# Down products of a feed-forward: from split three-pass and plain mixed to all plain fp32, at the end of the step

## The edit

The down products of all six units become plain fp32 products of `hm` with the unsplit w2, behind all up products; the high and low parts and their semaphores go, as do the buffers for them. In VectorE's order `multiply(5)` stands ahead of `shift_new(0)`. In the packed weights, the unsplit w2 (384 columns) takes the place of its former partial copy of 256 columns in the part that is loaded as it is, and leaves the part that is split into high and low, so that each of the four pieces of a layer's weight split is a quarter of 2,218 columns in place of a quarter of 2,602.

```diff
 FFN_PACK = offsets([("wq", 512), ("wk", 512), ("wv", 512), ("w1", 2 * HID),
-                    ("w2", 3 * P), ("wo", 512), ("b1", 6), ("ln_g", 1), ("ln_b", 1), ("b2", 1),
-                    ("qs", 1), ("ks", 1), ("w2_tail", 2 * P)])
-FFN_CUT = FFN_PACK["w2"][1]
+                    ("wo", 512), ("b1", 6), ("ln_g", 1), ("ln_b", 1), ("b2", 1),
+                    ("qs", 1), ("ks", 1), ("w2", 3 * P)])
+FFN_CUT = FFN_PACK["w1"][1]
...
-                def down_high(u):
...
-                def down_low(u):
...
                 def plain_down(u):
                     s, c = units[u]
                     m, out = HB[c], ps[:, NORMED[s], W:2 * W]
                     pe.wait_ge(hid.sem, hid.at(u + 1))
-                    last = pe.matmul(out, lhsT=w2_tail[0:m, (c - 1) * P:c * P], rhs=hm[0:m, u, :], start=False,
+                    last = pe.matmul(out, lhsT=w2[0:m, c * P:(c + 1) * P], rhs=hm[0:m, u, :], start=(c == 0),
                                      stop=(c == C - 1))
...
                 up_product(3)
-                down_high(0)
                 up_product(4)
-                down_low(0)
-                down_high(1)
                 up_product(5)
-                down_high(3)
-                down_low(1)
-                down_high(2)
-                down_low(2)
+                plain_down(0)
+                plain_down(1)
+                plain_down(2)
+                plain_down(3)
                 plain_down(4)
-                down_low(3)
                 plain_down(5)
                 keep_busy(pr, pe, PROJ, 4)
...
                 gelu_gate(1)
-                high_part(0)
                 gelu_gate(2)
                 gelu_gate(3)
-                high_part(2)
                 gelu_gate(4)
...
-                low_part(0)
-                low_part(1)
-                low_part(2)
-                low_part(3)
...
                 multiply(1)
-                high_part(1)
                 multiply(2)
                 multiply(3)
-                high_part(3)
                 multiply(4)
+                multiply(5)
                 if layer == 0:
                     shift_new(0)
-                multiply(5)
-                if layer == 0:
                     shift_new(1)
                 else:
                     finish(0)
                     finish(1)
```

More of the change, by code:

```diff
@@ L63 @@
 ROT_RING = 3
-HIGHS_BY = {"act": [0, 2], "dve": [1, 3]}
 LN_EPS = 1e-5
@@ L1523, in sb @@
             return pr.sb(name, shape, dt, ctx)
-        C, TAIL, W = len(HB), 2 * len(HB) - 2, T // 2
+        C, W = len(HB), T // 2
         self.XS = sb("shifted", [P, T])
@@ L1541, in __init__ @@
         self.hm = sb("hm", [P, 2 * C, W])
-        self.hh, self.hl = sb("fhh", [P, TAIL, W], F32R), sb("fhl", [P, TAIL, W], F32R)
         self.padded = pr.step("f_padded", 2)
@@ L1624, in layer_phase @@
     units = [(s, c) for s in range(HALVES) for c in range(C)]
-    TAIL = len(units) - 2
     W = T // HALVES
@@ L1631, in layer_phase @@
         qf, kn, kf, cr, cq, V, mx, nb, sm, rsm = b.qf, b.kn, b.kf, b.cr, b.cq, b.V, b.mx, b.nb, b.sm, b.rsm
-        Pr, PT, oT, xh, xl, hm, hh, hl = b.Pr, b.PT, b.oT, b.xh, b.xl, b.hm, b.hh, b.hl
+        Pr, PT, oT, xh, xl, hm = b.Pr, b.PT, b.oT, b.xh, b.xl, b.hm
         fsq, rs, h2, xc = rot_a[:, 0, :], rot_a[:, 1, :], rot_b[:, 0, :], rot_b[:, 1, :]
         base, gg = sq[:, 0, :], kn[:, 0:C, :].rearrange("p c (s w) -> p (c s) w", w=W)
-        b1, b2, ln_g, ln_b, w2_tail = part("b1"), part("b2"), part("ln_g"), part("ln_b"), part("w2_tail")
-        (w1h, w1l), (w2h, w2l) = both("w1"), both("w2")
+        b1, b2, ln_g, ln_b, w2 = part("b1"), part("b2"), part("ln_g"), part("ln_b"), part("w2")
+        w1h, w1l = both("w1")
         front_high = pr.step("f_shifted_b", HALVES)
@@ L1686, in layer_phase @@
         hid = pr.step("hidden", HALVES * C)
-        hha = pr.step("hidden_high", len(HIGHS_BY["act"]))
-        hhb = pr.step("g_high_by_dve", len(HIGHS_BY["dve"]))
-        hlow = pr.step("hidden_low", TAIL)
         dn = pr.step("down", HALVES)
@@ L1738, in heads_copied @@
             wait_copied(engine, HEADS_BY, o, oca, ocb)
-        def high_made(engine, u):
-            wait_copied(engine, HIGHS_BY, u, hha, hhb)
         def three_passes(pe, out, w, x, start, stop):
@@ L2131, in gelu_gate @@
                                    bias=b1[0:m, C + c:C + c + 1]).then_inc(gelu.sem, 1)
[L2133 to L2137, removed]
                 for s in range(HALVES):
@@ L2223, in half_sum @@
                         pool.tensor_tensor(base, base, X[:, :], ALU.add).then_inc(base_built.sem, 1)
[L2225 to L2230, removed]
                 if split is not None:
@@ L2390, in multiply @@
                                              in1=gg[0:m, u, :], op0=ALU.add, op1=ALU.mult).then_inc(hid.sem, 1)
[L2392 to L2396, removed]
                 def finish(s):
@@ L2515, in layer_phase @@
                      ptb, pv, oca, ocb, wod, x1d, g_shifted, g_shifted_b, cent, g_squared, var, root, inv, scaled, high,
-                     low, up, gelu, hid, hha, hhb, hlow, dn, fin):
+                     low, up, gelu, hid, dn, fin):
             step.end()
@@ L2824 @@
             "wq": wq[:, order], "wk": wk[:, order], "wv": wv, "wo": tiles(np, w["wo"], PAIRS),
-            "w1": w["w1"], "w2": tiles(np, w["w2"], 3), "b1": b1, "ln_g": w["ln_g"][:, None],
+            "w1": w["w1"], "b1": b1, "ln_g": w["ln_g"][:, None],
             "ln_b": w["ln_b"][:, None], "b2": w["b2"][:, None], "qs": twice(w["q_scale"]), "ks": twice(w["k_scale"]),
-            "w2_tail": tiles(np, w["w2"], 3)[:, 1:]})
+            "w2": tiles(np, w["w2"], 3)})
     c = {k[len("L1_attn_"):]: v for k, v in a.items() if k.startswith("L1_attn_")}
```

## The program it belongs to

```python
HID = int(DIM * 4 * 2 / 3)          # 341, with DIM = 128
def _layer(x, wqkv, qs, ksc, wo, lg, lb, w1, b1, w2, b2):
    ...                             # local attention
    x = x + o @ wo
    h = shift_token(x)              # upper half of the channels, one token later
    mu = h.mean(-1, keepdims=True)
    var = h.var(-1, keepdims=True)
    h = (h - mu) / jnp.sqrt(var + 1e-05) * lg + lb
    h = h @ w1 + b1
    a, g = jnp.split(h, 2, axis=-1)
    h = a * jax.nn.gelu(g, approximate=False)
    x = x + h @ w2 + b2
    return x
```

## Where the time went without the edit

| what | value |
|---|---|
| time, median of 3 | 636.56 us (634.55 to 636.75) |
| the profiled execution's own time | 635.07 us |
| its span, slowest of 8 cores | 633.1 us (cores 627.5 to 633.1) |
| granted TensorE clock, by core | 0.981 to 0.995 |
| busy share PE, DVE, ACT, POOL | 91%, 80%, 68%, 57% |
| ScalarE's copy to the high part (L2137) | x8 in the four layers, median 418 ns |
| VectorE's copy to the high part (L2396) | x8, median 351 ns |
| GpSimd's subtraction for the low part (L2229) | x16, median 761 ns |
| plain down products (L1960) | x8, two matmul records each |

### One profiled run, no edit

The page is one execution under the profiler, slowest core; times in us unless marked ns, Lnnn a source line. Parts: engine busy times, 40 slices in busy tenths (PEclk is TensorE's granted clock), DMA queues, the critical chain, the costliest instruction groups (busy, mean ns, idle before and its releaser), DMA issues. The chain is left out here.

```text
span 633.1 us, 9879 instructions; the slowest of 8 cores (627.5 to 633.1 us)
## 1 busy us (share of the span) xinstructions
PE 576.3 (91%) x3158; PEld 369.1 (58%) x3158; DVE 504.8 (80%) x814; ACT 431.6 (68%) x1051; POOL 362.3 (57%) x328
## 2 busy tenths in 40 slices
PE   7999999999899988988999997889779979898888
PEld 4677778533334333446777884567457746676566
DVE  2899888689996899759988978877796457867875
ACT  5657777587645866275778873788477766775786
POOL 1679999349962799237799991621341305303613
PEclk9999999999999999999999999989898999898999
DMA  7960000100000000020000002460230003201400
GB/s 197 300 222 1 1 2 0 47 1 1 1 0 0 1 1 0 1 84 2 2 1 1 1 2 83 143 203 5 67 120 8 2 0 118 75 2 47 130 19 17
DMA packets 11666, 30.10 MB, mean 48 GB/s; under 512 B 2528, under 2 KB 3296, under 8 KB 10208
## 3 DMA queue, kind: packets, MB, share of 16 engines
q1 hardware_dynamic: 11472, 29.42, 14.9%
q10 hardware_dynamic: 144, 0.07, 0.1%
HBM read 17.15 MB, written 0.26 MB: 28 GB/s over the span
## 5 line engine op out<-in xcount | busy, mean ns | idle before, releaser
L668 POOL TENSOR_TENSOR hlm<-hm,hhm 128x512 fp32r<-128x512 f32 x88 | 120.6, 1373 | 9.1 <-ACT hhm L577 8.4
L566 ACT ACTIVATE sgm<-banks 128x512 f32<-128x512 f32 x92 | 54.9, 596 | 39.5 <-PE banks L471 39.0
L467 PE MATMUL banks<-xhm,wghm 128*128 128x512 f32 x184 | 75.1, 408 | 6.6 <-DVE gum L321 3.5
L1164 POOL TENSOR_TENSOR dBu_mamba<-dtu_mamba,Bs_mamba 128x1024 f32<-128x1024 f32 x30 | 70.1, 2353 | 6.3 <-ACT Bs_mamba L1001 3.1
L471 PE MATMUL banks<-xlm,wghm 128*128 128x512 f32 x184 | 73.5, 400 | 0.0
L468 PE MATMUL banks<-xhm,wglm 128*128 128x512 f32 x184 | 73.3, 398 | 0.0
L1208 DVE TENSOR_TENSOR_SCAN hs_mamba<-banks,dBu_mamba 128x1024 f32<-128x1024 f32 x32 | 72.2, 2277 | 0.2
L321 DVE TENSOR_TENSOR gum<-banks,sgm 128x512 f32<-128x512 f32 x88 | 60.2, 685 | 15.1 <-ACT sgm L566 14.4
L329 DVE TENSOR_TENSOR hm<-banks,gum 128x512 f32<-128x512 f32 x88 | 59.2, 680 | 6.5 <-POOL hlm L668 4.9
L906 PE MATMUL banks<-ffn_raw,ident 128*128 128x512 f32 x128 | 62.9, 617 | 1.0 <-DVE ffn_raw L1222 1.0
L2073 ACT ACTIVATE Pr<-banks,nb,cq 128x128 f32<-128x128 f32 x128 | 56.9, 470 | 10.1 <-DVE nb L2314 10.0
(11 more groups left out here) (271 smaller groups left out, 1433.8 us busy)
## 6 DMA issues: line engine op xcount, KB each, us to landing
rot_c<-rot_b SPq DMA_DIRECT2D x64, 128.0 KB, 2.1
expert_raw<-in_experts SPq DMA_DIRECT2D x7, 1152.0 KB, 14.7
V<-V SPq DMA_DIRECT2D x28, 128.0 KB, 2.3
ffn_raw<-in_ffn SPq DMA_DIRECT2D x2, 1301.0 KB, 7.9
rot<-in_consts SPq DMA_DIRECT2D x2, 1024.0 KB, 8.8
mamba_w<-in_mamba SPq DMA_DIRECT2D x2, 696.0 KB, 14.7
ffn_vec<-in_ffn SPq DMA_DIRECT2D x2, 389.5 KB, 22.8
expert_raw<-in_experts SPq DMA_DIRECT2D x2, 192.0 KB, 4.5
```

Source lines behind the costliest of these rows:

```text
L467: pe.matmul(ps[:, bank, :], lhsT=wgh[:, s, at:at + P], rhs=xh[:, :], start=True, stop=False)
L566: act.activation(sg[:, q % 2, :], ps[:, 2 + q % 2, :], ACT.Silu).then_inc(silu.sem, 1)
L668: pool.tensor_tensor(hl[:, j % RING, :], h[:, j % HRING, :], hh[:, j % RING, :].bitcast(F32), ALU.subtract).then_inc(low.sem, 1)
L1164: pool.tensor_tensor(dBu[:, slot, :, :], dtu[:, :, :], Bs[:, slot, :].unsqueeze(1).to_broadcast([P, HALF, T]), ALU.mult).then_inc(driven.s ...
```

## Expected

The prediction took TensorE's and VectorE's orders to set all four feed-forward ends: 1.6 us gained per layer 0 and 0.4 per layer 1, 4.0 in all, plus 0.2 from the weight split, giving 632.4 us, range 630.3 to 635.2.

## Measured

The kernel now needs 0.92% less time.

The changed kernel takes 630.37 us (median of 4 runs, 629.33 to 631.33), the kernel before 636.65 us (4 runs, 634.55 to 636.97): a ratio of 0.9908 with a 95% interval of 0.9881 to 0.9934, which is 4.2 to 7.6 us. A second series on another occasion gave 0.9940 (0.9913 to 0.9966), 2.2 to 5.5 us. The profiled executions took 635.07 us before and 630.35 us after, their spans are 633.1 and 628.5 us. In some executions of every kernel two or more cores were granted a lower clock, 0.83 to 0.95, and the time is 1.4% to 6% longer: the ratios compare executions without that, and where a trace caught it, on cores 2 and 3, its lines are those of core 6, at 0.98 to 0.99.

The account below looks back on a forecast made before the run.

Parts of the forecast that it names:

- the end is set by the order of TensorE and of VectorE: All four feed-forwards: the instruction orders of TensorE and VectorE set the end; two layers of each kind gain 4.0 us.
- The cost of the plain product: Down products on TensorE: a plain product's two passes stream for 0.44 us, against 0.36 for three fp32r passes.
- The end of layer 0: Last feed-forward work in layer 0: second shift starts near 443.6 and not at 445.18, 1.6 us gained.
- The end of layer 1: Last feed-forward work in layer 1: products done at 630.1, where `finish` started at 630.48, 0.4 us gained.
- the last multiplication would no longer limit: VectorE, layer 0: the last multiplication comes near 442, before the plain products stream until 443.4, so it stops limiting.
- The weight split's pieces: Splitting weights into high and low: pieces shorter by 15%, mostly filling waits, given 0.2 us.
- Slower by a fall of the clock to 1.2 GHz: Six fp32 products take 5.3 us, layers lose 1.0 and 2.2 us each, about 643 us; slower by over 0.5%: 0.06.
- the total: Whole kernel: 4.0 us from the four feed-forward ends and 0.2 us from the weight split, giving 632.4 us.

## Afterwards

### Why the prediction was right in its direction and its mechanism, and small in its size

The main cause: the order in which TensorE and VectorE did the last work of each feed-forward, and much less its amount. The stretch from the load of the gelu table, which stands right ahead of the gates on ScalarE, to the start of the last sum went from 8.10 to 6.45 and 6.38 us in the two layers 0 and from 6.87 to 6.45 us in the two layers 1, 4.2 us in all. In the kernel before, with the last multiplication moved ahead of the first shifted sum and nothing else, the stretch in layer 0 went from 8.10 to 7.01 us; with the split products placed behind all up products as well, all four stretches came to 6.65 us; the plain fp32 form took the last 0.2 us off each, as it spares two waits of about 0.25 us for GpSimd's low parts. That is 2.2, 1.2 and 0.9 us (rounded, 4.2 together), in this order of the steps.

- The claim that the end is set by the order of TensorE and of VectorE in all four feed-forwards: right. The two changes of order alone gave 3.3 of the 4.2 us.
- The cost of the plain product, 0.44 us of streaming against 0.36 for three fp32r passes: right. Twelve records took 2.76 us, which is a latency of 0.16 and 0.43 for each of six products. The Trainium skill ("FP8 and Floating Point Precision", section "TensorE Precision Notes") counts four passes through the array for a true fp32 product; the trace comes near in time, with 0.43 to 0.44 us against 0.12 for one fp32r pass, though it shows only two records for each product.
- The end of layer 0, forecast 6.5 us after the table load, 1.6 us gained: measured 6.45 and 6.38, 1.65 and 1.7 gained. The end of layer 1, also forecast 6.5, 0.4 us gained: measured 6.45, 0.4 gained. That the last multiplication would no longer limit: it ended 0.3 us before the first shift even began.
- The weight split's pieces, 555 columns in place of 650, given 0.2 us. The first attention stage is 49.9 to 50.0 us on most cores of the three profiles with the short pieces, and 50.2 to 50.3 on most of the three with the long ones: 0.3 us in that one stage, so slightly under-sized. In the other three the cores scatter by more than that.
- Slower by a fall of the clock to 1.2 GHz in the run of fp32 products: it did not come. At that level twelve passes would take over 5 us; they took 2.76.
- The term that was mis-sized is the total. 4.2 us were forecast, and the first series measured 6.3 us, so that the time stayed within the range by 0.07 us only (630.37 us against a bound of 630.3). The mechanism does not account for those 2 us: the profiled executions differ by 4.7 us, the spans by 4.6, the mean over the cores of the last 240 us by 4.4. The same kernel measured a second time gained 3.8 us. Most of the difference lies in what was measured of the kernel before: its four executions of the first series have a median of 636.65 us, and the prediction took its 4.2 us off the median of three of them, 636.56; 18 further ones in the second series have a median of 635.26 us, 1.4 less. The changed kernel had a median of 630.37 us over its eight executions of both series, 4.9 less than that. Over the cores at a clock of 0.978 or more, the mean span fell from 631.2 to 627.0 us, 4.2 us. What is left, up to 0.7 us, stays open: the slowest of eight cores sets the time, and one attention stage of a core can differ by 1 to 3 us from that of its neighbour.

### What to carry to other kernels

Before work is taken out of a stage, look at what the last consumer waits for: here a wait placed in front of a ready multiplication in one engine's program order cost 1.1 us per layer, and one line moved gave it back. Splitting an operand to save passes pays only if the split is off the path: here two engines' copies and a third's subtractions, to spare 0.08 us of TensorE time per product, ended 0.2 us later per layer than no split at all. For a gain of under 1%, sum it from a fixed mark in the trace to the end of the stage on every core; the median of the kernel before was 1.4 us higher over four executions than over 18 others.

### What the runs showed of the hardware

The scatter of the attention stages goes with the granted clock. In the kernel before, the last one took 46.0 to 47.1 us on the four cores that had a mean clock of 1.00 from 574 to 617 us, 47.5 to 48.0 on the three at 0.96, and 49.6 on the one at 0.92. The clock also differed between the profiles before and after: from 446 to 492 us it was 0.93 on seven of eight cores before and 0.96 on six after, and the stage of that layer took 50.46 and 49.74 us on average; from 574 to 617 us it was 1.00 on four cores before and on one after, and the stage took 47.55 and 48.00 us.

On core 1, before (a window's start and end, its length, busy time and instructions of PE, PEld, DVE, ACT and POOL, the granted clock, DMA share and GB/s):

```profile
446.00:492.00 46.00, 40.76 (x396) 27.98 (x395) 33.97 (x65) 31.31 (x102) 17.23 (x14) 0.93 0.21 67
574.00:617.00 43.00, 37.67 (x394) 26.34 (x394) 34.23 (x66) 30.76 (x101) 15.23 (x13) 1.00 0.23 72
```

and after:

```profile
446.00:492.00 46.00, 40.81 (x415) 29.10 (x414) 34.82 (x68) 33.56 (x107) 17.46 (x14) 0.96 0.21 67
574.00:617.00 43.00, 38.88 (x402) 27.51 (x401) 31.87 (x63) 32.01 (x104) 17.34 (x14) 0.96 0.22 67
```

In the second profile of the changed kernel the first of the two stages was again shorter (49.68 us), but the second was not longer (47.66), so it is not shown that the change makes that stage longer. After the change the first attention stage took 51.5 us on one core, at 0.93, and 49.9 to 50.0 on the others, at 0.97. What TensorE did ahead of each fall to the lower level of 1.2 GHz is not shown by these runs.

A change of ScalarE's table lasted 1.28 us in every kernel here, and the first gate followed 0.01 to 0.02 us behind it. The Trainium skill ("ScalarE: Activation LUTs", section "What ACT_TABLE_LOAD costs") states 1283 ns for the load itself, which agrees. It is what the first gates wait for: after the change it ended at 437.08, and the up product of the first gate at 436.08 (435.80 and 0.28).
